# A decoder layer with cross attention and a mixture of experts: the key norm's refinement a step earlier, the first expert's gates between the last turnings, and token weights in four parts

## What was changed

The refinement of the keys' root moves from a batch's second step to its first, and ScalarE's root for it moves ahead of that step's exponentials. The first gate product of expert 0 is done between the last two attention steps, the second before the last pv; their up products, the first half's logits and the next products follow in a new order, with ScalarE's two first silus behind the last norm. The splits of expert 0's gate and up weights come a step earlier on ScalarE and GpSimd. The token weights, one run of VectorE operations before, are cut into four parts with one product of the second half between each two.

```diff
@@ -55,11 +55,11 @@
 
 STEPS = [((u, b), (v, b)) for b in range(2, B - 1) for u, v in (("k0", "k1"), ("v0", "k2"), ("v1", "k3"), ("v2", "s"))]
 STEPS += [((u, B - 1), (v, B - 1)) for u, v in (("k0", "k1"), ("k2", "k3"), ("v0", "s"), ("v1", "v2"))]
-STEPS += [(None, ("o", 0)), (("o", 1), None)] + [(("o", b), ("t2", b - 2)) for b in range(2, 7)] + [(("lg", 0), ("t2", 5))]
+STEPS += [(None, ("o", 0)), (("o", 1), None)] + [(("o", b), ("t2", b - 2)) for b in range(2, 7)] + [(None, ("t2", 5))]
 for i, units in enumerate(STEPS):
     UNITS += [("pv", i - 1)] if i else []
     UNITS += [u for u in units if u]
-UNITS += [("pv", N - 1), ("t2", 6), ("o", 7), ("t2", 7), ("lg", 1), ("tl",)]
+UNITS += [("pv", N - 1), ("t2", 6), ("o", 7), ("lg", 0), ("t2", 7), ("lg", 1), ("tl",)]
 AT = {u: i for i, u in enumerate(UNITS)}
 
 
@@ -591,6 +591,34 @@
                 else:
                     logits(b)
 
...
             scores(0)
             values(1, 1)
             values(1, 2)
@@ -615,34 +643,9 @@
                 turn(n, 2)
                 if n:
                     dense(STEPS[n][1])
...
+                if n == N - 2:
+                    first_product(0, 0, 0, False)
+
 
             def down(e, part):
                 pe.wait_ge(h_lo_done, 8 * e + 4 * part + 4)
@@ -659,14 +662,16 @@
                     mm.then_inc(down_mm, 1)
 
 
-            pe.wait_ge(exp_done, 8 * N)
-            gate_up(0, 0, 0)
+            first_product(0, 0, 1, False)
             pv(N - 1)
+            first_product(0, 0, 0, True)
             turn_x2(6)
-            gate_up(0, 0, 1)
+            first_product(0, 0, 1, True)
             project_out(7)
-            gate_up(0, 0, 2)
+            logits(0)
+            first_product(0, 0, 2, False)
             turn_x2(7)
+            first_product(0, 0, 2, True)
             gate_up(0, 0, 3)
             logits(1)
             first_product(0, 1, 0, False)
@@ -908,6 +913,8 @@
                 if m == 0:
                     split_o(0)
                 turned(n, 1)
+                if g == 0 and b and b < B - 1:
+                    key_root(b + 1)
                 if n == 0:
                     dense_out(STEPS[n][1])
                 if m >= 2:
@@ -922,8 +929,6 @@
                     exps(n + 2, 2, 4)
                 if m >= 0 and m < 6:
                     split_o(m + 1)
-                if g == 0 and b and b < B - 1:
-                    key_root(b + 1)
                 if g == 2 and b + 3 < B:
                     ctx_split(b + 3)
                 if n == N - 10:
@@ -936,10 +941,12 @@
                     act.wait_ge(wr_zero, 2)
                     act.wait_ge(d_wr, 16)
                     hi(wr_hi[:, :, 0:E], wr_raw[:, :, :]).then_inc(wr_hi_done, 1)
-                elif n >= N - 6 and n < N - 2:
+                elif n == N - 6 or n == N - 5:
                     split_e(0, 0, n - N + 6, n - N + 7)
-                elif n >= N - 2:
-                    split_e(0, 1, 2 * (n - N + 2), 2 * (n - N + 2) + 2)
+                elif n == N - 4:
+                    split_e(0, 0, 2, C)
+                elif n == N - 3 or n == N - 2:
+                    split_e(0, 1, 2 * (n - N + 3), 2 * (n - N + 3) + 2)
 
             exps(0, 0, 4)
             values_out(1, 1)
@@ -949,15 +956,18 @@
             for n in range(N):
                 attend(n)
 
-            def gate_up(e, part, c):
+            def silus(e, part, c):
                 n = 8 * e + 4 * part + c
-                t0 = part * HALF
                 act.wait_ge(gate_mm, n + 1)
                 if n >= 2:
                     act.wait_ge(hf_done, n - 1)
                 elif n == 0:
                     act.wait_ge(k_fin, 8 * B)
                 act.activation(silu[n % 2][:], ps[:, unit_banks(e, part, c)[0], 0:HALF], ACT.Silu).then_inc(silu_done, 1)
+
+            def split_h(e, part, c):
+                n = 8 * e + 4 * part + c
+                t0 = part * HALF
                 act.wait_ge(hf_done, n + 1)
                 if n == 0:
                     act.wait_ge(ot_lo_done, B)
@@ -965,19 +975,25 @@
                     act.wait_ge(down_mm, NT * e - (0 if part else 3))
                 hi(h_hi[:, c, t0:t0 + HALF], hf[n % 2][:]).then_inc(h_hi_done, 1)
 
+            def gate_up(e, part, c):
+                silus(e, part, c)
+                split_h(e, part, c)
+
             xt_out(5)
             split_o(7)
             x2_norm(6)
             xt_out(6)
-            gate_up(0, 0, 0)
-            split_e(0, 2, 0, C)
-            gate_up(0, 0, 1)
-            act.preload_act_table_set("natural_log_exp_and_others")
             x2_root(7)
             x2_norm(7)
+            silus(0, 0, 0)
+            silus(0, 0, 1)
+            logits_out(0)
             xt_out(7)
+            split_h(0, 0, 0)
+            split_h(0, 0, 1)
+            split_e(0, 2, 0, C)
+            gate_up(0, 0, 2)
             split_e(1, 1, 0, C)
-            gate_up(0, 0, 2)
             gate_up(0, 0, 3)
             logits_out(1)
             act.preload_act_table_set("natural_log_exp_and_others")
@@ -1063,6 +1079,8 @@
 
             def key_refine(b):
                 dve.wait_ge(k_root_done, b + 1)
+                if b:
+                    dve.wait_ge(k_fin, 8 * b)
                 refine(ka[:], kr0[:], ka[:], kx[:]).then_inc(dve_own, 1)
                 dve.wait_ge(dve_own, own.next())
 
@@ -1248,8 +1266,9 @@
                 if n == 0:
                     q_norm(1)
                 if b and b < B - 1:
-                    if g == 1:
+                    if g == 0:
                         key_refine(b + 1)
+                    elif g == 1:
                         key_norm(b + 1, 0)
                         key_norm(b + 1, 1)
                     elif g > 1:
@@ -1279,7 +1298,7 @@
                 dve.wait_ge(silu_done, n + 1)
                 dve.wait_ge(up_mm, n + 1)
                 if n >= 2:
-                    dve.wait_ge(h_hi_done, n - 1)
+                    dve.wait_ge(h_lo_done, n - 1)
                 dve.tensor_tensor(hf[n % 2][:], silu[n % 2][:], ps[:, unit_banks(e, part, c)[1], 0:HALF], ALU.mult)\
                    .then_inc(hf_done, 1)
 
@@ -1327,13 +1346,15 @@
                 dve.tensor_tensor(dist[:], dist[:], rnk[:], ALU.max).then_inc(router_dve, 1)
                 dve.wait_ge(router_dve, 2)
 
-            def token_weights():
+            def token_zones():
                 step(dve.tensor_scalar(rnk[:], inh[:], ZONE_LO, None, ALU.is_ge))
                 step(dve.scalar_tensor_tensor(rnk[:], inh[:], ZONE_HI, rnk[:], ALU.is_le, ALU.mult))
                 dve.wait_ge(router_act, 3)
                 step(dve.tensor_tensor(wtok[:], zone[:], rnk[:], ALU.mult))
                 step(dve.tensor_reduce(s1[:], wtok[:], AX.X, ALU.add))
                 step(dve.tensor_scalar(s1[:], s1[:], 1e-8, None, ALU.is_lt))
+
+            def token_ranks():
                 fb_e = fb[:].unsqueeze(3).to_broadcast([P, NT, E, E])
                 fb_j = fb[:].unsqueeze(2).to_broadcast([P, NT, E, E])
                 step(dve.tensor_tensor(rank2[:], fb_j, fb_e, ALU.is_gt))
@@ -1343,9 +1364,13 @@
                 step(dve.tensor_tensor(rank2[:], rank2[:], tril[:].unsqueeze(1).to_broadcast([P, NT, E, E]), ALU.mult))
                 step(dve.tensor_reduce(inh[:], rank2[:], AX.X, ALU.add))
                 step(dve.tensor_tensor(rnk[:], rnk[:], inh[:], ALU.add))
+
+            def token_fallback():
                 step(dve.scalar_tensor_tensor(fb[:], rnk[:], 1.5, fb[:], ALU.is_lt, ALU.mult))
                 over_sum(fb)
                 step(dve.tensor_tensor(fb[:], fb[:], s1[:].unsqueeze(2).to_broadcast([P, NT, E]), ALU.mult))
+
+            def token_weights():
                 step(dve.tensor_scalar(s1[:], s1[:], -1.0, 1.0, ALU.mult, ALU.add))
                 step(dve.tensor_tensor(wtok[:], wtok[:], s1[:].unsqueeze(2).to_broadcast([P, NT, E]), ALU.mult))
                 step(dve.tensor_tensor(wtok[:], wtok[:], fb[:], ALU.add))
@@ -1354,21 +1379,25 @@
             xt_rest(5)
             diagonal(N - 1)
             xt_rest(6)
+            x2_add(7)
+            x2_sums(7)
+            x2_rstd(7)
             product(0, 0, 0)
             product(0, 0, 1)
-            x2_add(7)
-            x2_sums(7)
+            xt_rest(7)
             product_rest(0, 0, 0)
-            x2_rstd(7)
             product_rest(0, 0, 1)
-            xt_rest(7)
             for c in range(2, FC):
                 gate_up(0, 0, c)
             zones()
             gate_up(0, 1, 0)
+            token_zones()
+            gate_up(0, 1, 1)
+            token_ranks()
+            gate_up(0, 1, 2)
+            token_fallback()
+            gate_up(0, 1, 3)
             token_weights()
-            for c in range(1, FC):
-                gate_up(0, 1, c)
             dve.wait_ge(d_acc, 16 * n_acc)
             add(0, 0)
             add(0, 1)
@@ -1520,8 +1549,14 @@
                         for c in range(C):
                             until_read(pool, ("kt", 1, c))
```

(41 more changed lines are left out.)

## The computation

```python
def attn_ref(x, Wq, Wkv, Wo, bo):    # here every allowed pair is masked, so v is averaged
    ...
    qk = jnp.where(allowed, -1000000000.0, qk)
    return jnp.dot(softmax(qk) @ v, Wo) + bo

def xattn_ref(x, context, ...):
    q = rms_norm(linear(x, q_w, q_b), norm_q_w)
    k = rms_norm(linear(ctx_txt, k_w, k_b), norm_k_w); v = linear(ctx_txt, v_w, v_b)
    k_img = rms_norm(linear(ctx_img, k_img_w, k_img_b), norm_k_img_w); v_img = linear(ctx_img, v_img_w, v_img_b)
    return linear(attention(q, k, v) + attention(q, k_img, v_img), o_w, o_b)   # 16 heads of 32

def ffn_ref(x, Wg, Wu, Wd, Wr, temperature):                                 # 8 experts, F = 512
    weights = golden_weights(x, Wr, temperature)
    h = silu(einsum('btd,edf->betf', x, Wg)) * einsum('btd,edf->betf', x, Wu)
    return einsum('bte,betd->btd', weights, einsum('betf,efd->betd', h, Wd))

def golden_weights(x, Wr, temperature):
    inh = sigmoid(x @ Wr / temperature)
    weights = exp(-abs(inh - 1/e) / 0.1) * (LOWER <= inh <= UPPER)
    # where a token's weights sum to nothing: the two best of exp(-distance / 0.3), by rank, over their sum
    return weights / maximum(sum(weights), 1e-8)
```

## Baseline

| what | value |
|---|---|
| time, median of 3 runs | 867.44 us (862.82 to 869.3) |
| profiled execution: its time, its span | 863.21 us, 861.5 us |
| TensorE (PE) busy | 791.7 us, 92% |
| VectorE (DVE) busy | 387.4 us, 45% |
| ScalarE (ACT) busy | 349.6 us, 41% |
| GpSimd (POOL) busy | 342.4 us, 40% |
| mean granted clock of TensorE | 0.984 |
| PE's share of the chain that ended last | 72% |

### Its profile

One profiled execution on the slowest core, in us unless ns is written; L12 is line 12 of the kernel. 1 busy time (PEld: TensorE's weight loads), 2 busy tenths in 40 slices (PEclk: granted clock), 3 DMA queues, 4 the chain that ended last, 5 costly groups with the idle time before them and its releaser, 6 DMA issues.

```text
span 861.5 us, 12247 instructions
## 1 busy us (share of the span) xinstructions
PE 791.7 (92%) x4799; PEld 666.7 (77%) x4799; DVE 387.4 (45%) x658; ACT 349.6 (41%) x912; POOL 342.4 (40%) x305
## 2 busy tenths in 40 slices
PE   4998979899898886879799999999999999999998
PEld 3778857676676664668689888988888899889896
DVE  4576764656657667625623223223222332232222
ACT  3533467676676776745304114113131141131120
POOL 4924645665765755715505207006033060070000
PEclk9999989999999999999899999999999999999999
DMA  9421010110010110162020030210210211300002
GB/s 307 187 97 37 2 37 1 38 39 5 35 37 2 49 50 1 51 196 86 15 99 34 1 132 15 89 59 1 98 49 1 99 50 41 106 1 1 1 1 86
DMA packets 20473, 48.08 MB, mean 56 GB/s; under 512 B 2000, under 2 KB 2512, under 8 KB 19648
## 3 DMA queue, kind: packets, MB, share of 16 engines
q1 hardware_dynamic: 20416, 47.31, 16.5%
HBM read 43.61 MB, written 1.84 MB: 53 GB/s over the span
## 4 chain that ended last, share of the span: by engine, by line
PE 72%; DVE 13%; ACT 8%; issue 4%; DMA 2%; POOL 0%; SPq 0%; ACTq 0%; DVEq 0%
PE ps L240 23%; PE ps L242 22%; PE ps L241 22%; ACT prob L837 5%; DVE nmax L1177 2%; PE ps L530 2%; PE ps L514 2%; DMA X<-in_x 2%; DVE ctx_lo L1009 2%; PE ps L546 1%; DVE stats L1021 1%; ACT KR L730 1%; DVE KR L1072 1%; DVE pt L1188 1%; DVE QF L1088 0%
## 5 line engine op out<-in xcount | busy, mean ns | idle before, releaser
L1499 POOL TENSOR_TENSOR eg_lo<-eg_raw,eg_hi 128x512 fp32r<-128x512 f32 x32 | 43.2, 1377 | 248.6 <-ACT eg_hi L706 248.6
L837 ACT ACTIVATE prob<-ps,nmax 112x257 f32<-112x257 f32 (+1 forms) x256 | 103.4, 428 | 68.9 <-DVE nmax L1177 68.9
L1283 DVE TENSOR_TENSOR hf<-silu,ps 128x448 f32<-128x448 f32 x64 | 39.7, 621 | 188.1 <-PE ps L242 176.9
L1488 POOL TENSOR_TENSOR prob<-prob,prec 112x1028 f32<-112x1028 f32 x64 | 91.2, 1447 | 38.1 <-DVE prec L1182 37.7
L706 ACT ACTIVATE h_hi<-hf 128x448 fp32r<-128x448 f32 x64 | 37.1, 580 | 167.8 <-DVE hf L1283 139.4
L960 ACT ACTIVATE silu<-ps 128x448 f32<-128x448 f32 x64 | 34.3, 537 | 165.5 <-PE ps L242 165.4
L240 PE MATMUL ps<-xt_hi,eg_hi 128*128 128x448 f32 x256 | 95.0, 371 | 6.1 <-DVE hf L1283 6.1
L240 PE MATMUL ps<-xt_hi,eu_hi 128*128 128x448 f32 x256 | 94.6, 369 | 1.2 <-POOL eu_lo L1499 1.2
L242 PE MATMUL ps<-xt_hi,eg_lo 128*128 128x448 f32 x256 | 94.7, 370 | 0.0
L241 PE MATMUL ps<-xt_lo,eg_hi 128*128 128x448 f32 x256 | 94.6, 369 | 0.0
L241 PE MATMUL ps<-xt_lo,eu_hi 128*128 128x448 f32 x256 | 94.0, 367 | 0.0
(11 more groups left out here) (234 smaller groups left out, 1666.2 us busy)
## 6 DMA issues: line engine op xcount, KB each, us to landing
eg_raw<-in_wg SPq DMA_DIRECT2D x8, 1024.0 KB, 5.4
eu_raw<-in_wu SPq DMA_DIRECT2D x8, 1024.0 KB, 6.1
ed_raw<-in_wd SPq DMA_DIRECT2D x8, 1024.0 KB, 5.4
ctx_raw<-in_ctxT SPq DMA_DIRECT2D x8, 768.0 KB, 4.5
txt_raw<-in_ctx_txt SPq DMA_DIRECT2D x2, 944.0 KB, 11.0
X<-in_x SPq DMA_DIRECT2D x1, 1792.0 KB, 13.5
out<-acc SPq DMA_DIRECT2D x7, 256.0 KB, 2.0
wk_raw<-in_wkT SPq DMA_DIRECT2D x1, 1024.0 KB, 5.0
```

The lines of the kernel that those rows point to most:

```text
L837: act.activation(prob[g][:, r, k0:k1], ps[0:S, r, k0:k1], ACT.Exp, bias=nmax[:, g, r, kind:kind + 1], accum_out=psums[:, g, r, kind:kind + ...
L1283: dve.tensor_tensor(hf[n % 2][:], silu[n % 2][:], ps[:, unit_banks(e, part, c)[1], 0:HALF], ALU.mult)\
L1488: pool.tensor_tensor(p, p, prec[:, g, :, kind:kind + 1].to_broadcast([S, R, k1 - k0]), ALU.mult)\
L1499: pool.tensor_tensor(lo[e % 2][:, c0:c1, :], raw[e % 2][:, c0:c1, :], f(w[e % 2][:, c0:c1, :]), ALU.subtract)\
```

## Expected

TensorE is busy without a gap from about 430 us, so less idling before that comes off the end: 8, 3 and net 6.5 us sum to 17.5 us, 867.4 to about 850 us, range 841 to 861 us.

## Timing with the edit

The edit saved 2.7% of the run time.

The changed kernel takes 842.23 us (median of four runs, 841.61 to 843.3), the kernel before, on the same chips, 865.97 us (862.82 to 869.3). The ratio is 0.9727, with a 95% interval of 0.9685 to 0.9768. The spans of the two profiled executions differ by 21.6 us (861.5 and 839.9).

What follows compares the result with a forecast made beforehand.

Steps and rivals of the forecast that it cites:

- three places: Attention steps, last turnings and token weights, where TensorE would idle less before about 430 us; together 17.5 us.
- The first term: Attention steps: TensorE's six waits ahead of the scores, read as waits for normalised keys, shrink; 8 of 11.8 us saved.
- the second: Last turnings: TensorE's waits for xn (1.9 us) and eu_lo (1.2 us) go; 3 us saved.
- the third: Token weights in four parts: hf wait 6.1 us and slow clock 2.5 us go, about 2 us wait comes; net 6.5.
- the discount: Attention steps: only 8 of the 11.8 us counted, as other waits lie close behind and moving VectorE work can cost.
- a risk to the exponentials: First attention steps: in the counter-case, the earlier root delays exponentials and the kernel ends near 868 us.
- The strongest counter-case: Six waits are for exponentials and only move, split weights hold the additions as long as hf; only about 3 us remain.

## Looking back

### Why the prediction held within its range, and where its terms were off

The prediction was 850 us from three savings, 8 + 3 + 6.5 us; the kernel went from 866 to 842.2 us, 23.7 us instead of 17.5, inside the forecast range of 841 to 861 us. The direction and the three places were right. The first term was far too small, the second somewhat, and the third too large; that the errors partly cancel is luck.

**The main cause is the key norm.** It was predicted that TensorE's six waits ahead of the scores (11.8 us, put down to "issue") were waits for the next batch's keys, which VectorE refines too late. That held: in the trace before, the scores start 0.1 us after the keys' last multiplication in all six, and with only the key norm's part of the change the kernel took 850.0 instead of 867.1 us, 17.1 us less, and one wait of 0.7 us was left. The 1.53 us that the prediction quoted for the refinement's first operation was a long case of it; the median was 0.85.

**The step that failed is the discount.** The prediction counted 8 of the 11.8 us, since "other waits of the step lie close behind". None took the place: the six attention steps that hold these waits fell from 60.5 to 45.4 us, by 15.1 us, more than the wait itself. What was left out is the clock. The waits give 11.1 us. The other 4 us lie in three of the six steps, whose granted clock was 0.84 or 0.85 before and 1.00 after; the other three, at 1.00 before and after, got shorter by their wait alone, within 0.07 us. In one of the three, eight score products behind a wait of 3.2 us took 1.61 us at the lower level instead of 0.90.

The medians differ by 2 us more than the steps in the traces. The traced run of the kernel before took 863.2 us at a mean granted clock of 0.984, while its 25 runs went from 862.7 us at 0.986 to 872.0 us at 0.970. So a usual run of it seems to lose more to the clock than the traced one; no trace of such a run was taken.

**What the prediction did not say** is that the root has to move as well; it named the earlier root only as a risk to the exponentials. With the root alone moved, the ratio to before was 0.9977 (0.995 to 1.0003), no difference that can be told. With the refinement alone moved it was 0.9967 (0.9938 to 0.9995), 2.2 us: VectorE then waited 23.7 us in six waits for the root, the maxima of the next scores stood behind it in VectorE's order, and the six steps ahead of the old long ones grew from 44.5 to 58.4 us. My own expectation for that run, 8 to 14 us, missed: I counted 1 to 3 us for each wait, where it was 4 us, and named only the reciprocals as standing behind it, not the maxima. Both moves together gain 17.1 us.

**The last turnings** of the second norm's result were put at 3 us, by the two waits for xn, that norm's output, and eu_lo, the rest of expert 0's up weights. Alone this part gave 4.7 us (862.4 against 867.1). Those two waits fell by 2.5 us (xn from 1.9 to 0.6 us, eu_lo from 1.2 to none). What was left out is the wait for xt_lo, the rest of the split of the turned result: from step 29's pv to the last of the logits' turnings it fell from 3.5 to 1.8 us, as the first half's logits, which had waited 2.2 us for it, now come later.

**The token weights** were put at 6.5 us: 6.1 us of wait for the second product hf and 2.5 us of slow clock saved, 2 us of new wait for the additions paid. The gross was right: with the ranks and the masking of the fallback weights left out, the stretch from the logits' turning to the end took 448.8 us instead of 457.4, 8.6 us less. The price of the new wait was too small. It was 3.3 us, not 2, and the clock fell behind it too (0.77 and 0.89 in the ten microseconds from 411 us), to which the other 1.9 us go. So 5.2 of the 8.6 us are lost again, and the split is worth some 3 us, 2.7 to 3.4 by the traces. In the chain ahead of the additions some VectorE operations took longer than in the kernel before: the first rank comparison 1.65 instead of 0.64 us, two h_lo 1.32 and 1.60 us instead of 0.62, all three while GpSimd ran its splits of expert weights; the masking of the fallback weights took 0.14 us instead of 1.20. Together that is 1.7 us more. It would account for the longer wait, but no run shows it alone.

The strongest counter-case was that the six waits were for exponentials and would only move. It is out: with the refinement and the root moved, and nothing else, they were gone. With the refinement alone they did mostly move, into the steps ahead, but as a wait for the root. The three parts, 17.1 and 4.7 us measured alone and 2.7 to 3.4 us by the traces, add up to about 25 us beside the 23.7 measured for all.

### What to carry to other kernels

A wait that the profile puts down to "issue" can have a plain producer: look which write by another engine ended just before the wait did. Price a TensorE wait with the slow clock that the trace shows behind earlier ones (here behind three of six), both for waits that go and for waits that come in their place. Moving work earlier on an engine that works in order pays only if its input is ready there; otherwise the engine waits with everything behind it, so move the producer too.

### What the runs showed of the hardware

VectorE's operations on SBUF took very different times for one shape. The refinement's three operations (nanoseconds minimum/median/maximum) before:

```profile
L1013 DVE TENSOR_TENSOR ka<-kr x8: 541/852/1602, 77.9 to 322.5; 128x376 f32<-128x376 f32 x8
L1015 DVE SCALAR_TENSOR_TENSOR ka<-ka,kx x8: 549/1296/1516, 78.5 to 323.1; 128x376 f32<-128x376 f32 x8
L1017 DVE SCALAR_TENSOR_TENSOR ka<-ka,kr x8: 549/846/1162, 79.1 to 324.5; 128x376 f32<-128x376 f32 x8
```

and in the changed kernel:

```profile
L1029 DVE TENSOR_TENSOR ka<-kr x8: 540/541/1275, 80.2 to 301.6; 128x376 f32<-128x376 f32 x8
L1031 DVE SCALAR_TENSOR_TENSOR ka<-ka,kx x8: 549/612/1391, 80.8 to 302.7; 128x376 f32<-128x376 f32 x8
L1033 DVE SCALAR_TENSOR_TENSOR ka<-ka,kr x8: 549/624/1168, 81.4 to 303.9; 128x376 f32<-128x376 f32 x8
```

The sum of the medians fell from 3.0 to 1.8 us, and it is 1.8 us too with the key norm's part alone. Before, GpSimd ran an operation of over 1 us beside one of the three in seven of the eight batches, and now it does so in two. How the two meet is seen in the changed kernel's timeline:

```profile
348.52 5.03 POOL L1528 TENSOR_TENSOR eu_lo<-eu_raw,eu_hi 128x512 fp32r<-128x512 f32 x4
...
350.88 1.45 DVE L1029 TENSOR_TENSOR lna<-lnr 112x1 f32<-112x1 f32 x1
352.36 1.20 DVE L1031 SCALAR_TENSOR_TENSOR lna<-lna,lnx 112x1 f32<-112x1 f32 x1
```

These VectorE operations have one element per partition and take 0.16 us in the median; the second ends at 353.56 us, when GpSimd's four operations end (348.52 + 5.03 = 353.55). The Trainium skill, page "SBUF — State Buffer", section "SBUF: two separate sides", says that a VectorE operation with two SBUF inputs and a GpSimd operation that reads SBUF need the same port pair, and that whichever starts first holds it for its whole instruction while the other waits. This trace agrees, with 1.45 and 1.20 us instead of 0.16.

The slow clock came behind short waits, and not behind each: of the six waits ahead of the scores in the kernel before (2.03, 1.66, 1.09, 1.98, 1.84 and 3.21 us), it came behind the first, the second and the last. The step with the wait of 1.66 us took 10.6 us, with its first matmuls of 512 columns starting every 0.43 us, and the one with 1.98 us took 9.35 us, with the same matmuls every 0.23 us.
